# Causal self-attention with four heads taking turns at each block of queries, and earlier weight loads for the dense experts

## The chip, the cores and the metric

One core of one Trainium2 chip. The metric is the device time of one launch in microseconds (us), on the one core that the program uses. Lower is better.

## What is computed

The reference is a stack of four layers, each a cross-attention block and a feed-forward block, on x of shape (2, 1024, 256). Only two pieces are touched.

Layer 1 begins with a self-attention of 16 heads of width 32 over 1024 tokens, for each of the 2 batch rows. The mask is applied after the softmax: the row sum runs over all 1024 keys, and the kernel keeps the keys at and after the query (its right-hand triangle), as its loops `range(q, QB)` show.

```python
q = einsum('bsc,hcd->bhsd', xn, wq); k, v alike
a = softmax(einsum('bhsd,bhtd->bhst', q, k) * D**-0.5, axis=-1)
a = a * mask                       # causal mask on the softmax's result
o = einsum('bhst,bhtd->bhsd', a, v)
x_out = x + concat_heads(o) @ li1_w + li1_b
```

The feed-forward block of layer 0 has 8 experts. The kernel computes all 8 for each of 512 tokens and weights the results ("dense"): `inter = (up + 1) * gate * sigmoid(1.702 * gate)`, with gate and up from `x @ gate_up_proj`, and then `inter @ down_proj`.

## The kernel before, in words

The program is a sequence of stages. A stage opens with a barrier and fresh semaphores (`stage`, L52), and inside it each engine has a program of its own in a fixed order. Waits on semaphores tie the engines together. Nothing is reordered by a planner: what stands in an engine's program runs in that order.

**Self-attention** (`self_attention`, L1143). Q, K and V stand in SBUF: QT and KT turned (128 partitions hold 4 heads of 32 rows), V in rows. The 32 (batch row, head) pairs form 8 passes of 4 heads. A unit is one head and one block of 128 queries, and 32 units make a pass. Before, a pass runs head by head, and in a head over the 8 blocks q = 0 to 7.

In order to keep precision, DVE splits Q and K into high and low parts (`split`, four instructions for a pass), and SP copies them from SBUF to SBUF into stacks of 4 x 32 rows (`stack`: 8 DMAs for a head). A unit is then:

- PE `scores`: 128 queries against 1024 keys, two products of 512 columns, into one of two pairs of PSUM banks (L1217)
- DVE `maxima`: the row maximum over 1024 columns (L1304)
- ACT `exps`: exp of 1024 columns with the row sum (L1269), into `pr`
- POOL: the triangle mask on the diagonal block (L1205)
- PE `turn`: 8 - q transposes, up to four "near" ones into bank 4 (L1227) and the rest, "far", into bank 5 (L1233)
- ACT `copy_near` (L1278) and DVE `copy_far` (L1312): bank 4 and bank 5 to `pT` in SBUF
- PE `values`: 8 - q products (L1244), the turned probabilities (128 columns) as the stationary operand and 32 columns of V as the moving one
- DVE `normal`: a reciprocal and a scaling of 128 x 32 (L1317, L1319)

PE's order for unit n is scores(n+2), turn(n), values(n-1). Scores(n+2) waits for exp(n), since they share a pair of banks. ACT's order is exps(n+1), copy_near(n), and DVE's is maxima(n+2), copy_far(n), normal(n-1).

**Output projection** (`out_project`, L965). For each of 16 row blocks POOL gathers the 512 columns of a row block (L990), PE turns them in four transposes (L1003), ACT copies (L1032), PE multiplies by the weights (L1011), and DVE does three additions (L1058, L1062, L1066).

**Dense experts** (`layer0_ffn`, L2044). A loop of four turns takes two experts in each. SP waits at the head of each turn until all products of the turn before are done (`y_ready`) and then loads gate-up weights (512 KB) and down weights (256 KB) for both. PE runs `hidden` for both experts (L2141) and then `down` for both (L2150), and waits for a pair of loads with one semaphore for each expert (L2137).

```python
with sp.Fori(0, E // 2) as i:
    for e in range(2):
        sp.wait_ge(y_ready, after(2 * NT * i))
```

Of the kernel before, what the change touches and what calls it, by code (L numbers as in the profile page):

```python
# [37 lines left out]
def after(n):  # L38


    return n + START
# [1100 lines left out]

def self_attention(nc, k, QT, KT, V):  # L1143

# [3 lines left out]
    NB = BATCH * (16 // HG)  # L1151
    QT = QT[:, :, :].rearrange("p a n -> p (a n)")
    KT = KT[:, :, :].rearrange("p a n -> p (a n)")
    V = V[:, :, :, :].rearrange("p a t n -> p (a t n)")
    UNITS = [(h, q) for h in range(HG) for q in range(QB)]
    NU = len(UNITS)
    HALF = QB // 2
    NW = HG * HALF
    wide_before = lambda n: n // QB * HALF + min(n % QB, HALF)
    LOAD = 16 * 8  # L1160
    with ExitStack() as held:
        sb = tiles(nc, held)
        parts = sb("parts", [P, 4, SEQ])
        qst, kst = sb("qst", [P, 2, SEQ]), sb("kst", [P, 2, SEQ])
        pr = sb("pr", [P, 4, SEQ])
        pT = sb("pT", [P, 2, SEQ])
        neg = sb("neg", [P, 2])
        rs = sb("rs", [P, 4])
        inv = sb("inv", [P, 2])
        with stage(nc, "split_done", "even_stacked", "odd_stacked", "s_ready", "max_done", "exp_done", "masked",  # L1170
                   "near_turned", "near_copied", "far_turned", "far_copied", "o_ready", "inverse_done", "o_done") as (
                block, split_done, even_stacked, odd_stacked, s_ready, max_done, exp_done, masked,
                near_turned, near_copied, far_turned, far_copied, o_ready, inverse_done, o_done):
            stacked = (even_stacked, odd_stacked)

            @block.sync
            def _(sp):
                def stack(it, h):

                    r = slice(SH * (h % HG), SH * (h % HG + 1))  # L1180
                    for m, (qpart, kpart) in enumerate(((0, 2), (1, 2), (0, 3), (1, 3))):
                        to = slice(SH * m, SH * (m + 1))
                        sp.dma_start(qst[to, h % 2, :], parts[r, qpart, :]).then_inc(stacked[h % 2], 16)
                        sp.dma_start(kst[to, h % 2, :], parts[r, kpart, :]).then_inc(stacked[h % 2], 16)

                sp.wait_ge(split_done, after(4))
                stack(0, 0)
                stack(0, 1)
                with sp.Fori(0, NB - 1) as it:
                    for h in range(2, HG + 2):  # L1190


                        sp.wait_ge(max_done, after(it * NU + QB * (h - 1)))
                        stack(it, h)
# [1569 lines left out]
```

## Time and profile before

| | |
|---|---|
| median of 3 runs | 3672.36 us (3669.99 to 3673.28) |
| the profiled execution | 3669.99 us |
| its span, first to last instruction | 3668.2 us |
| mean granted TensorE clock | 0.858 |
| PE busy | 2816.7 us, 77% |
| DVE busy | 2214.5 us, 60% |
| ACT busy | 1282.8 us, 35% |

A busy share is an average over all stages. The stages run one after the other, so each stage has a bound of its own, and what a change there is worth is read from that stage's own rows. A matmul of float32 operands shows as two records each, and so do its weight loads. One line of a timeline holds neighbouring instructions of the same kind; its second number runs from the start of the first to the end of the last.

### The profile page before, as it was taken

Reading aid. Unit: us, or ns where it says so; the run is one execution under the profiler, and the core shown is the slowest. Engines: PE = TensorE matmul, PEld = TensorE weight load, DVE = VectorE, ACT = ScalarE, POOL = GpSimd, SP = SyncE. Lnnn points to the kernel's source line nnn. Section 1 sums busy time; section 2 is a strip of 40 time slices with the busy share of each in tenths; the row PEclk is TensorE's granted clock in tenths of the full one; section 3 lists DMA queues with packets and bytes.
Section 4 is the critical chain, followed back from the end, with each engine's and each line's share of the span. In section 5 each row is a group of like instructions: output and inputs, shape, how many; then the busy total and the mean of one; then the engine's idle time right before and its main releaser. Section 6 shows DMA issues by size and latency. Waiting matters only on the chain. (4 is left out here: it accounts for less than half of the span.)

```text
span 3668.2 us, 52708 instructions
## 1 busy us (share of the span) xinstructions
PE 2816.7 (77%) x16078; PEld 2309.8 (63%) x16078; DVE 2214.5 (60%) x4620; ACT 1282.8 (35%) x2563; POOL 712.6 (19%) x921
## 2 busy tenths in 40 slices
PE   6975979999997589762888387889698799786363
PEld 4842468888886458662888365458674498555363
DVE  4646468888876656651676465865466754653364
ACT  1410257776752123210332023545223453211231
POOL 1011011221231011203332301221101211100443
PEclk7987989999998789885889688999899999895677
DMA  0010022222210000012321201000000000100332
GB/s 31 5 47 25 18 58 57 57 57 57 57 31 25 9 6 8 25 58 93 109 77 52 63 3 58 1 12 0 31 1 18 1 1 6 48 3 26 127 107 76
DMA packets 70762, 141.50 MB, mean 39 GB/s; under 512 B 11889, under 2 KB 44649, under 8 KB 69481
## 3 DMA queue, kind: packets, MB, share of 16 engines
q1 hardware_dynamic: 66025, 127.31, 11.5%
q0 software_dynamic: 4608, 12.59, 1.1%
q8 instruction: 66, 1.08, 0.1%
q14 instruction: 63, 0.52, 0.0%
HBM read 81.08 MB, written 25.17 MB: 29 GB/s over the span
## 5 line engine op out<-in xcount | busy, mean ns | idle before, releaser
L299 PE MATMUL ps<-w2h,hh 128*128 128x256 f32 x896 | 272.7, 304 | 90.2 <-DVE hl L293 63.4
L1304 DVE TENSOR_REDUCE neg<-ps 128x1 f32<-128x1024 f32 x256 | 313.0, 1223 | 22.2 <-PE ps L1217 19.8
L299 PE MATMUL ps<-xh,w1h 128*128 128x512 f32 (+2 forms) x704 | 260.5, 370 | 80.5 <-ACT hw L2510 26.0
L1269 ACT ACTIVATE pr<-ps,neg 128x1024 f32<-128x1024 f32 x256 | 285.2, 1114 | 97.2 <-DVE neg L1304 96.6
L1244 PE MATMUL ps<-V,pT 128*128 (+1 forms) x2304 | 287.1, 271 | 4.2 <-ACT pT L1278 4.2
L1244 PEld LDWEIGHTS ps<-V,pT 128*128 128x128 f32 x2304 | 286.1, 197 | 6.4 <-ACT pT L1278 5.0
L300 PE MATMUL ps<-w2l,hh 128*128 128x256 f32 x896 | 263.0, 294 | 0.0
L301 PE MATMUL ps<-w2h,hl 128*128 128x256 f32 x896 | 262.5, 293 | 0.0
L300 PE MATMUL ps<-xl,w1h 128*128 128x512 f32 (+2 forms) x704 | 254.3, 361 | 0.0
L301 PE MATMUL ps<-xh,w1l 128*128 128x512 f32 (+2 forms) x704 | 252.9, 359 | 0.0
L299 PEld LDWEIGHTS ps<-w2h,hh 128*128 128x128 f32 x896 | 182.0, 203 | 104.3 <-issue 96.6
L1205 POOL TENSOR_TENSOR pr<-pr,upper 128x128 f32<-128x128 f32 x256 | 119.8, 468 | 621.8 <-ACT pr L1269 621.8
L1217 PE MATMUL ps<-kst,qst 128*128 128x512 f32 x512 | 197.0, 468 | 47.7 <-ACT pr L1269 32.9
L293 DVE TENSOR_TENSOR hl<-hw,hh 128x320 fp32r<-128x320 f32 (+3 forms) x304 | 223.1, 734 | 10.4
L242 PE MATMUL ps<-ident,xn 128*128 128x128 f32 x360 | 65.0, 339 | 194.6 <-DVE xn L208 151.9
L299 PEld LDWEIGHTS ps<-xh,w1h 128*128 128x128 f32 x704 | 141.7, 201 | 106.7 <-issue 44.1
L242 PEld LDWEIGHTS ps<-ident,xn 128*128 128x128 f32 x360 | 54.8, 179 | 210.6 <-issue 160.8
L300 PEld LDWEIGHTS ps<-w2l,hh 128*128 128x128 f32 x896 | 182.6, 204 | 0.0
L1708 PE MATMUL ps<-O,xT 128*128 128x512 f32 x384 | 175.7, 610 | 8.5 <-DMA O<-in_L_ffn_wqkv 8.5
L301 PEld LDWEIGHTS ps<-w2h,hl 128*128 128x128 f32 x896 | 181.9, 203 | 0.0
L1011 PE MATMUL ps<-ws,OT 128*128 128x256 f32 x640 | 161.7, 397 | 0.0
L1278 ACT ACTIVATE pT<-ps 128x512 f32<-128x512 f32 (+3 forms) x256 | 131.4, 513 | 73.4 <-PE ps L1227 73.0
(332 smaller groups left out, 6410.5 us busy)
## 6 DMA issues: line engine op xcount, KB each, us to landing
qst<-parts SPq DMA_DIRECT2D x128, 128.0 KB, 2.4
kst<-parts SPq DMA_DIRECT2D x128, 128.0 KB, 2.4
w1s<-in_L_ffn_c_fc SPq DMA_DIRECT2D x8, 1024.0 KB, 5.9
w2s<-in_L_ffn_c_proj SPq DMA_DIRECT2D x8, 1024.0 KB, 8.8
w1s<-in_L_ffn_w SPq DMA_DIRECT2D x8, 1024.0 KB, 7.0
w2s<-in_L_ffn_w SPq DMA_DIRECT2D x8, 1024.0 KB, 9.5
sent<-zeros SPq DMA_DIRECT2D x7, 1024.0 KB, 6.7
xs<-sent SPq DMA_DIRECT2D x8, 640.0 KB, 3.9
```

Of the source, the lines that this page charges most:

```text
L242: m = pe.transpose(psT[:, u // 2, (u % 2 * KD + c) * P:(u % 2 * KD + c + 1) * P], xn[:, u, c * P:(c + 1) * P], k.ident[:, :])
L293: return eng.tensor_tensor(low, whole, high.bitcast(F32), ALU.subtract)
L299: pe.matmul(out, lh, rh, start=start, stop=False)
L300: pe.matmul(out, lh, rl, start=False, stop=False)
L301: return pe.matmul(out, ll, rh, start=False, stop=stop)
L1011: mm = pe.matmul(k.ps[:, 2 + u, 0:D], OT[:, u, c * P:(c + 1) * P], ws[:, c, :], start=(c == 0), stop=(c == NB - 1))
L1217: mm = pe.matmul(k.ps[:, 2 * (n % 2) + j, :], qst[:, h % 2, q * P:(q + 1) * P].bitcast(F32R), kst[:, h % 2, j * 512:(j + 1) * 512].bitcast ...
L1244: mm = pe.matmul(k.ps[:, 6 + n % 2, 0:SH], pT[:, n % 2, (c - q) * P:(c - q + 1) * P], V[:, bass.ds((it * QB + c) * P + h * SH, SH)], start ...
L1269: act.activation(pr[:, n % 4, :], k.ps[:, 2 * (n % 2):2 * (n % 2) + 2, :].rearrange("p a n -> p (a n)"), ACT.Exp, bias=neg[:, n % 2:n % 2 ...
L1278: act.activation(pT[:, n % 2, 0:near], k.ps[:, 4, 0:near], ACT.Copy).then_inc(near_copied, 1)
L1304: dve.tensor_reduce(neg[:, n % 2:n % 2 + 1], k.ps[:, 2 * (n % 2):2 * (n % 2) + 2, :], AX.XY, ALU.max, negate=True).then_inc(max_done, 1)
L1708: mm = pe.matmul(out, xT[:, c, at:at + P], ws[:, c, j * LW:(j + 1) * LW], start=(c == 0), stop=(c == KD - 1))
```

## The change

In self-attention the four heads of a pass now take turns at a block of queries (q outside, head inside; four units of one q are a "quad"). Keys have a ring of five stacks (`kst`), queries are stacked in halves of a pass for all four heads (`qst`), and 48 DMAs are issued for a pass. The values products are collected: once for a quad, four heads together, V's 32 columns are the stationary operand and the turned probabilities (128 columns) are the moving one, and the four heads write partitions 0-31, 32-63, 64-95 and 96-127 of one bank. So the output stands turned. Reciprocals are spread to 128 x 128 on DVE, turned on PE, copied on ACT and multiplied on DVE once for a quad. The split of near and far transposes is by a table. `pr` and the high key part use the rows of `base` as scratch, and the loops over passes are written out.

The projection behind it (`out_project_turned`) multiplies QT as it stands, with no gathering, transposing and copying. In the dense experts each load waits only for the last reader of its own buffer.

The diff, cut to what is spoken of:

```diff
+    near = lambda q: (4, 4, 4, 3, 2, 2, 2, 1)[q]
+    far = lambda q: QB - q - near(q)
...
+                def stack_keys(m):
...
+                    for j, src in enumerate((parts[1][r, :], parts[1][r, :], low, low)):
+                        sp.dma_start(kst[SH * j:SH * (j + 1), m % KR, :], src).then_inc(keys_stacked[m % KR], 16)
+                def stack_queries(it, f):
...
+                        for j, src in enumerate((high, low, high, low)):
+                            sp.dma_start(qst[SH * j:SH * (j + 1), f, h, :], src).then_inc(queries_stacked[f], 16)
...
+                for it in range(1, NB):
+                    before = (it - 1) * NU
+                    sp.wait_ge(split_done, after(4 * it + 4))
+                    sp.wait_ge(s_ready, after(before + NU // 2))
+                    stack_queries(it, 0)
+                    for h in range(HG):
+                        m = it * HG + h
+                        if m >= KR:
+                            old = m - KR
+                            sp.wait_ge(s_ready, after(old // HG * NU + (QB - 1) * HG + old % HG + 1))
+                        stack_keys(m)
+                    sp.wait_ge(s_ready, after(before + NU))
+                    stack_queries(it, 1)
...
+                def scores(n):
+                    q, h, m = row_block(n), head(n), key_head(n)
                     if q == 0:
+                        pe.wait_ge(keys_stacked[m % KR], after(key_loads(m)))
+                    if h == 0 and q % (QB // 2) == 0:
+                        pe.wait_ge(queries_stacked[q // (QB // 2)], after(16 * 4 * HG * (n // NU + 1)))
+                    pe.wait_ge(exp_done, after(n - 1))
...
+                def values(Q):
+                    n, q, it = Q * HG, Q % QB, Q // QB
+                    pe.wait_ge(near_copied, after(n + HG))
+                    pe.wait_ge(far_copied, after(wide_before(n + HG)))
+                    pe.wait_ge(o_done, after(Q))
                     for c in range(q, QB):
-                        mm = pe.matmul(k.ps[:, 6 + n % 2, 0:SH], pT[:, n % 2, (c - q) * P:(c - q + 1) * P],
-                                       V[:, bass.ds((it * QB + c) * P + h * SH, SH)], start=(c == q), stop=(c == QB - 1))
+                        for h in range(HG):
+                            at = (it * QB + c) * P + h * SH
+                            mm = pe.matmul(k.ps[h * SH:(h + 1) * SH, 6, 0:P], V[:, at:at + SH],
+                                           pT[:, home(n + h) + c - q, :], start=(c == q), stop=(c == QB - 1))
...
+                for n in range(ALL):
+                    if n + 2 < ALL:
+                        scores(n + 2)
+                    turn(n)
+                    if n and head(n) == 0:
+                        turn_inverse(quad(n) - 1)
+                        values(quad(n) - 1)
...
+                def normal(Q):
+                    dve.wait_ge(o_ready, after(Q + 1))
+                    dve.wait_ge(inverse_copied, after(Q + 1))
+                    dve.tensor_tensor(QT[:, Q * P:(Q + 1) * P], k.ps[:, 6, 0:P], invT, ALU.mult).then_inc(o_done, 1)
...
+                for n in range(ALL):
+                    if n + 2 < ALL:
+                        maxima(n + 2)
+                    if n + NU < ALL and n % NU == 6 * HG - 4:
+                        split_high(n // NU + 1)
+                    if n + NU < ALL and n % NU == 6 * HG - 2:
+                        split_low(n // NU + 1)
+                    if far(row_block(n)):
+                        copy_far(n)
+                    if head(n) == HG - 1:
+                        inverse(quad(n))
+                    if n >= HG and head(n) == 1:
+                        normal(quad(n) - 1)
...
+def out_project_turned(nc, k, OT, w, brow, add_to, also):
...
+                        mm = pe.matmul(k.ps[:, t % 4, 0:D], OT[:, c, t * P:(t + 1) * P], ws[:, c, :],
+                                       start=(c == 0), stop=(c == NB - 1))
...
-                with sp.Fori(0, E // 2) as i:
+                for e in range(2):
+                    load_up(e, e)
+                    load_down(e, e)
+                with sp.Fori(0, E // 2 - 1) as i:
                     for e in range(2):
 
-                        sp.wait_ge(y_ready, after(2 * NT * i))
...
+                        sp.wait_ge(h_ready, after(2 * NF * i + NF * (e + 1)))
+                        load_up(2 * i + 2 + e, e)
+                    for e in range(2):
+                        sp.wait_ge(y_ready, after(2 * NT * i + NT * (e + 1)))
+                        load_down(2 * i + 2 + e, e)
...
-                    pe.wait_ge(w_loaded[e], after(32 * (i + 1)))
+                    pe.wait_ge(up_loaded[e], after(16 * (i + 1)))
...
+                    pe.wait_ge(down_loaded[e], after(16 * (i + 1)))
```

**PE in self-attention before**, two units in the middle of a head (q = 2 and q = 3): scores of the unit after the next, the transposes, then the values of the unit before. REGISTER_ALU rows only compute what a wait compares with.

```order
L1217 MATMUL ps<-kst,qst 128x512 x2
L1227 MATMUL ps<-ident,pr 128x128 x4
L1231 REGISTER_ALU
L1233 MATMUL ps<-ident,pr 128x128 x2
L1244 MATMUL ps<-V,pT 128x32 x7
L1215 REGISTER_ALU
L1217 MATMUL ps<-kst,qst 128x512 x2
L1227 MATMUL ps<-ident,pr 128x128 x4
L1231 REGISTER_ALU
L1233 MATMUL ps<-ident,pr 128x128
L1244 MATMUL ps<-V,pT 128x32 x6
```

**PE in self-attention after**, from the last unit of the first quad (q = 0) to the second unit of the next. L1249 is scores, L1260 far and L1266 near transposes (`base_rows` is the scratch that holds `pr`), L1273 turns the reciprocals, L1283 is values.

```order
L1249 MATMUL ps<-kst,qst 128x512 x2
L1260 MATMUL ps<-ident,base_rows 128x128 x4
L1266 MATMUL ps<-ident,base_rows 128x128 x4
L1249 MATMUL ps<-kst,qst 128x512 x2
L1260 MATMUL ps<-ident,base_rows 128x128 x3
L1266 MATMUL ps<-ident,base_rows 128x128 x4
L1273 MATMUL ps<-ident,KT 128x128
L1283 MATMUL ps<-pT,V 32x128 x32
L1249 MATMUL ps<-kst,qst 128x512 x2
L1260 MATMUL ps<-ident,base_rows 128x128 x3
L1266 MATMUL ps<-ident,base_rows 128x128 x4
```

What stood as 5 to 8 values products behind each unit now stands as 32 in one piece behind the first unit of the next quad, and scores of the unit after that stand behind them.

**SP's queue at a pass boundary after**: the last two of the 16 DMAs that stack queries for the first half of the next pass (the first of them waits for `split_done`), then the four key stacks, then the first of the 16 for the second half. Before, a head's 8 DMAs stood behind a wait of their own for the head two ahead.

```order
L1207 DMA qst<-q_high 32x512
L1207 DMA qst<-QT 32x512
L1198 DMA kst<-base_rows 32x1024 x2
L1198 DMA kst<-KT 32x1024 x2
L1198 DMA kst<-base_rows 32x1024 [waits s_ready]
L1198 DMA kst<-base_rows 32x1024
L1198 DMA kst<-KT 32x1024 x2
L1198 DMA kst<-base_rows 32x1024 [waits s_ready]
L1198 DMA kst<-base_rows 32x1024
L1198 DMA kst<-KT 32x1024 x2
L1198 DMA kst<-base_rows 32x1024 [waits s_ready]
L1198 DMA kst<-base_rows 32x1024
L1198 DMA kst<-KT 32x1024 x2
L1207 DMA qst<-q_high 32x512 [waits s_ready]
```

What the first scores of a pass need now stands behind 20 DMAs on this queue, where it was 8.

## Rows read from the trace of the kernel before

**Rows 1.** Page, part 1, and TensorE's granted clock in 40 slices of the span

```profile
PE 2816.7 (77%) x16078; PEld 2309.8 (63%) x16078; DVE 2214.5 (60%) x4620; ACT 1282.8 (35%) x2563; POOL 712.6 (19%) x921
...
PEclk7987989999998789885889688999899999895677
```

**Rows 2.** Busy time by stretch, self-attention: us, PE, PEld, DVE, ACT, POOL, granted clock, DMA

```profile
553.00:628.00 75.00, 69.73 (x502) 63.04 (x500) 60.79 (x118) 53.90 (x97) 15.02 (x32) 0.93 0.25 56
```

**Rows 3.** Groups of instructions, 478 to 1067: busy us, mean ns of one, idle before

```profile
L1304 DVE TENSOR_REDUCE neg<-ps 128x1 f32<-128x1024 f32 x256 | 313.0, 1223 | 22.2 <-PE ps L1217 19.8
L1244 PE MATMUL ps<-V,pT 128*128 (+1 forms) x2304 | 287.1, 271 | 4.2 <-ACT pT L1278 4.2
...
L1319 DVE TENSOR_SCALAR QT<-ps,inv 128x32 f32 (+1 forms) x254 | 63.7, 251 | 34.5 <-DVE inv L1317 11.0
```

**Rows 4.** Timeline, a heavy unit: start, length to the last end, engine, line

```profile
562.43 0.71 PE L1217 MATMUL ps<-kst,qst 128*128 128x512 f32 x2
...
562.97 0.60 PE L1227 MATMUL ps<-ident,pr 128*128 128x128 f32 x4
...
563.41 0.38 PE L1233 MATMUL ps<-ident,pr 128*128 128x128 f32 x2
...
563.62 1.65 PE L1244 MATMUL ps<-V,pT 128*128 x14
563.67 0.60 ACT L1278 ACTIVATE pT<-ps 128x512 f32<-128x512 f32 x1 [1.32 <-PE ps L1227]
564.31 0.41 DVE L1312 COPY pT<-ps 128x256 f32<-128x256 f32 x1
...
565.11 0.48 PE L1217 MATMUL ps<-kst,qst 128*128 128x512 f32 x1
```

**Rows 5.** Timeline, light units (q = 6 and 7)

```profile
573.18 1.11 ACT L1269 ACTIVATE pr<-ps,neg 128x1024 f32<-128x1024 f32 x1 [0.21 <-DVE neg L1304]
...
574.43 0.73 PE L1217 MATMUL ps<-kst,qst 128*128 128x512 f32 x2 [0.45 <-ACT pr L1269]
...
575.21 1.23 DVE L1304 TENSOR_REDUCE neg<-ps 128x1 f32<-128x1024 f32 x1
...
576.35 0.68 DVE L1312 COPY pT<-ps 128x512 f32<-128x512 f32 x1
576.47 1.12 ACT L1269 ACTIVATE pr<-ps,neg 128x1024 f32<-128x1024 f32 x1
```

**Rows 6.** One register instruction in each split: the pass's period

```profile
L1297 DVEq FUSED_REGOPS  x7: 53/53/53, 527.5 to 971.4; - x7
```

**Rows 7.** Timeline, float32 products of 512 columns in the projection stage before

```profile
439.44 5.31 PE L654 MATMUL ps<-wv,xT 128*128 128x512 f32 x12
```

**Rows 8.** SP's queue and PE at the start of self-attention

```profile
471.27 0.66 SPq L1183 DMA_DIRECT2D qst<-parts  x1
...
475.77 0.59 SPq L1184 DMA_DIRECT2D kst<-parts  x1
...
478.26 2.07 PE L1217 MATMUL ps<-kst,qst 128*128 128x512 f32 x4 [12.91 <-DMA kst<-parts]
```

**Rows 9.** Two of the split's four instructions: ns min/median/max

```profile
L1295 DVE TENSOR_SCALAR parts<-QT x8: 693/694/694, 467.6 to 971.2; 128x1024 int32 x7, 128x1024 int32<-128x1024 int32 x1
...
L1299 DVE TENSOR_TENSOR parts<-QT,parts x8: 1224/1226/1227, 468.9 to 972.8; 128x1024 f32<-128x1024 f32 x8
```

**Rows 10.** Timeline, PE just behind light units: four transposes

```profile
556.98 1.02 PE L1227 MATMUL ps<-ident,pr 128*128 128x128 f32 x4
```

**Rows 11.** Timeline, output projection: PE's rows of two neighbouring row blocks

```profile
1091.82 1.89 PE L1011 MATMUL ps<-ws,OT 128*128 128x256 f32 x8
...
1093.99 1.89 PE L1011 MATMUL ps<-ws,OT 128*128 128x256 f32 x8
```

**Rows 12.** Timeline, dense experts: the start of a turn of the loop

```profile
274.49 16.98 PE L2141 MATMUL ps<-xT,gu 128*128 128x512 f32 x32 [4.62 <-DMA dn<-in_L_ffn_down_proj]
281.35 0.75 DVE L2169 TENSOR_SCALAR gate<-ps,cols_sb 128x512 f32<-128x512 f32 x1 [10.84 <-PE ps L2141]
```

More of the change, by code:

```diff
@@ L1169, in self_attention @@
[L1169 to L1174, printed above, removed]
+        parts = (sb("q_high", [P, SEQ]), scratch[:, 3 * SEQ:4 * SEQ])
@@ L1176, in _ @@
             @block.sync
             def _(sp):
[L1178 to L1184, printed above, removed]
@@ L1246, in values @@
                     mm.then_inc(o_ready, 1)
-                def units(it, last):
-                    for n in range(NU):
-                        if n + 2 < NU or not last:
-                            scores(it, n + 2)
-                        turn(it, n)
-                        if n:
-                            values(it, n - 1)
-                    values(it, NU - 1)
-                scores(0, 0)
-                scores(0, 1)
-                with pe.Fori(0, NB - 1) as it:
-                    units(it, False)
@@ L1280, in units, with copy_near @@
-                def units(it, last):
-                    for n in range(NU):
-                        if n + 1 < NU or not last:
-                            exps(it, n + 1)
-                        copy_near(it, n)
-                exps(0, 0)
-                with act.Fori(0, NB - 1) as it:
-                    units(it, False)
-                units(NB - 1, True)
+                                   accum_out=rs[:, quad(n) % 2, head(n):head(n) + 1]).then_inc(exp_done, 1)
+                def copy_near(n):
+                    w = near(row_block(n)) * P
+                    if head(n) == 1:
+                        act.wait_ge(o_ready, after(quad(n)))
+                    act.wait_ge(near_turned, after(n + 1))
+                    act.activation(pT[:, home(n):home(n) + near(row_block(n)), :].rearrange("p a n -> p (a n)"),
+                                   k.ps[:, 4, 0:w], ACT.Copy).then_inc(near_copied, 1)
@@ new lines, in copy_inverse @@
+                def copy_inverse(Q):
+                    act.wait_ge(inverse_turned, after(Q + 1))
+                    act.wait_ge(o_done, after(Q))
+                    act.activation(invT, k.ps[:, 7, 0:P], ACT.Copy).then_inc(inverse_copied, 1)
+                exps(0)
+                for n in range(ALL):
+                    if n + 1 < ALL:
+                        exps(n + 1)
+                    copy_near(n)
+                    if n and head(n) == 0:
+                        copy_inverse(quad(n) - 1)
```

269 lines of the change are left out of this document (157 added, 112 removed).

## The prediction

> **What bounds the kernel now.** I read the page first. PE is busy 77% of the span and its granted clock differs from slice to slice [rows 1], so the stages have to be read apart. Self-attention is the stage that the change rewrites. By its stretches PE is busy 69.7 us of 75, DVE 60.8 and ACT 53.9, at a granted clock of 0.93 [rows 2]. The groups add the waits: the values products are the largest PE group (287 us in 2304 records) with almost no idle time before them, while each maximum on DVE takes 1.22 us [rows 3].
>
> How long PE really needs is seen in the starts of a heavy unit [rows 4]. Scores take 0.54 us (562.43 to 562.97), four transposes 0.44 (to 563.41, so 0.11 each), and 14 values records 1.49 (563.62 to 565.11), or 0.106 each. For a pass of 32 units that is 32 x 0.54 = 17.3, 144 transposes x 0.11 = 15.8 and 288 records x 0.106 = 30.5, in all 63.6 us. A pass lasts (971.4 - 527.5) / 6 = 74.0 us [rows 6]. The rest is a lower clock and the turns between light and heavy units. So PE sets the pace of the heavy units.
>
> Light units show another floor [rows 5]. Exp of a unit starts at 573.18, the scores that were waiting for its banks at 574.43, their maximum at 575.21, and their exp at 576.47. That is 3.29 us for two units, 1.65 each, a loop through all three engines. The change keeps this loop.
>
> **Self-attention, the steady pace.** For heavy units the same loop gets longer, since copy_near stands between two exps on ACT. From a maximum to the next but one: the transposes (0.11 each), the copy (0.60 for 512 columns, rows 4's ACT row), exp 1.11, scores 0.73, and 0.46 for latencies and semaphores, which I estimate from the gaps between the rows of the light units. For q = 0 this is (0.88 + 0.60 + 2.30) / 2 = 1.89 us a unit, for q = 1, 2, 3 it is 1.84, 1.78 and 1.67, and from q = 4 the floor of 1.65 holds. DVE needs no more: 1.15 for a maximum and 0.68 for the largest far copy. Four heads each: 4 x (1.89 + 1.84 + 1.78 + 1.67 + 4 x 1.65) = 55.1 us a pass.
>
> The split stays, 2 x 0.69 + 2 x 1.22 = 3.8 us of DVE time [rows 9]. Once for a quad DVE now has a reciprocal and a product of 128 x 128 in place of four small pairs, and ACT one more copy. No row has these forms. The nearest are 0.25 for 128 x 32 [rows 3] and 0.41 for a copy of 128 x 256 [rows 4]. I take 0.3 for each of DVE's, 4.8 us a pass, and let a third of it show, 1.5 (bounds 0 and 4.8). The transpose of the reciprocals, 0.11, goes with the values.
>
> **The values in one piece.** This decides the sign. Before, each product held 128 columns and moved 32. Now it holds 32 and moves 128. Float32 products of 512 columns take 5.31 / 12 = 0.44 us a record [rows 7], so a quarter of that, 0.107 after the last one's tail is taken off, is the price of a record of 128 columns if each runs alone. That is as much as before: nothing is gained unless the four heads, which use different columns of PE and write different partitions, run beside each other. Then a quarter of it is the lower bound, 0.027. No row here has such products. I take 0.030, near the lower end, because the operands of the four heads have nothing in common. For one key block of four heads (8 records) that is 0.24 us, with bounds 0.21 and 0.86.
>
> The Trainium skill, TensorEngine Tiling, section Tiling Modes, says that column tiles operate independently, but also that changing the mode drains the engine, which happens twice in a quad. TensorE: Matmul & The Clock Gate, Part 3, gives 2.38x for three column tiles. Carried over to four at the same efficiency that would be 0.034 a record, an estimate from the page, and 7 us more than my sum. No run here shows it yet.
>
> Where the piece stands costs more than its length. Behind it on PE are scores(n+3), and DVE's next maximum waits for them. In the loop above PE has about 0.45 us to spare there (0.3 until exp frees the banks and 0.15 before DVE would want them). So a piece of c key blocks costs 0.24c - 0.45. This shows for c = 8, 7, 6, 5 and 4: 30 x 0.24 - 2.25 = 5.0 us a pass. The pieces with c = 3, 2 and 1 fall into the next term.
>
> **The pass boundary.** SP issues DMAs 0.64 us apart, (475.77 - 471.27) / 7, and the last of 8 landed and was used at 478.26, 2.5 us after its start [rows 8]. A pass's first scores now need 20 DMAs, and they can only start when the low parts are split, which follows maximum 24 of the pass before. From the end of that maximum: 2.4 for the low split, 19 x 0.64 + 2.5 = 14.7 for the DMAs, then 0.73 + 1.22 for scores and maximum, 19.1 us. Eight units at 1.65 and the split would take 15.6. So 3.5 us show. The next three heads' keys follow at 4 x 0.64 = 2.56 each where the pace is 1.89, 2.0 more. I take 5.3 (bounds 0, if issues of half the bytes are quick, and 8). PE's queue is blocked in this wait, but ACT and DVE have nothing else to do either.
>
> The clock: just behind light units four transposes took 1.02 us in place of 0.60 [rows 10], so PE ran at its lower level there. The change has 12 light units in a row in each pass where there were 3 or 4. I add 1.5 us a pass (bounds 0 and 4).
>
> A pass: 55.1 + 3.8 + 1.5 + 5.0 + 5.3 + 1.5 = 72.2 against 74.0, so 8 x -1.8 = -14.4. The last pass has no boundary behind it, -5.3. At the start of the stage 12 more DMAs stand ahead of the first scores, 12 x 0.64 = +7.7. **Self-attention: -12.0 us.**
>
> **Output projection.** A row block takes 1093.99 - 1091.82 = 2.17 us [rows 11], in which PE's transposes alternate with its products. Without them 8 records of 256 columns remain, 8 x 0.214 = 1.71 us, and DVE's three additions fit beside them. 16 x 0.46 = **-7.4 us** (bounds -3, if DVE and the loads hold it, and -12).
>
> **Dense experts.** A turn starts with 4.62 us of waiting for loads, and PE is cold after it: the first gate on DVE starts at 281.35 [rows 12]. PE's last product before it ended at 274.49 - 4.62 = 269.87. With the weights there, 8 records of 0.43 follow and the gate starts at about 273.6, 7.7 us earlier. The new loads run beside DVE's chain of some 15 us and cost nothing; were this cover gone, the 4.62 would come back. Three turns, of which I count 7.0 each: **-21 us** (bounds 3 x 4.62 = -14, and -23).
>
> **Sum.** -12.0 - 7.4 - 21.0 = -40.4. The profiled execution took 3669.99 us, 2.4 below the median. 3672.4 - 40.4 = 3632, and I say 3631. A measurement of this kernel can tell about 0.2%, 7 us, from no change.
>
> **Rivals.**
> - *The four heads' products run one after another* (slower). The operands' price of 0.107 a record then holds. The pieces cost 30 x 0.86 - 2.25 = 23.5 a pass, 18.5 more, 148 in all, less 12 since PE keeps its clock: 3767 us. It turns slower than before from 0.24 + 40.4 / 240 = 0.41 us a key block, 0.051 a record. For it: all products in this trace run so. Chance 0.20.
> - *Two abreast.* Each product has two records for the same columns (2304 for 1152 products) [rows 3], and in program order the second has to wait for the first, so that only neighbours overlap: 0.43 a key block, 10.6 a pass, +45 us: 3676, with 3660 to 3692 around it. The Trainium skill, TensorE: Matmul & The Clock Gate, Part 3, says that matmuls keep program order in start and end, which would give this case. Chance 0.20.
> - *The boundary is covered and the clock stays up*: 7 x 5.3 + 12 less, 3582. Against it speaks the queue's even spacing in all passes. Chance 0.10.
> - *The clock falls for whole light stretches*: some 2.5 us more a pass, 3651. Chance 0.08.
> - The forecast, 3590 to 3665: 0.42.
>
> **How the numbers follow.** Faster: nearly all of the forecast, the third and fourth rivals and a quarter of the second, 0.60. Within 0.2%: 0.14. Slower: the first rival and the upper part of the second, 0.26. The range reaches from below the third rival to above the second and leaves out the first: 3575 to 3700.
>
> **What would show it.** Right: values records with starts about 0.03 apart; passes of 72 us; a wait of PE for DMA at each of seven boundaries, of 3 to 6 us; exps 1.65 apart in the light quads; no wait for loads in turns 2 to 4 of the experts; row blocks 1.7 apart in the projection. Wrong: values starts at 0.05 or more; ACT and DVE idle for 3 us or more behind each of the first quads; no wait for DMA at the boundaries.

## The result and the profile after

The change takes **3639.9 us** (median of 4 runs, 3638.02 to 3644.48) beside 3671.69 us for the kernel before, a ratio of 0.9911 (0.9896 to 0.9926): 31.8 us less, or 0.9%. Its profiled execution took 3640.7 us.

The page's busy shares and the granted clock in 40 slices, to be laid beside [rows 1]:

```profile
PE 2706.2 (74%) x16078; PEld 2107.0 (58%) x16078; DVE 2190.9 (60%) x4300; ACT 1265.3 (35%) x2611; POOL 705.2 (19%) x905
...
PEclk7987979888988789865999688999899899895677
```

PE lost 110 us of busy time and the kernel 29 us of span: PE gave up much that was not the bound any longer. In the stage of self-attention the clock is lower: three slices show 8 where 9 stood, and one 7 where 8 stood.

The groups of self-attention in the change (465 to 1045): busy us, mean ns, idle before, against [rows 3]:

```profile
L1352 DVE TENSOR_REDUCE neg<-ps 128x1 f32<-128x1024 f32 x256 | 308.8, 1206 | 129.6 <-PE ps L1249 127.5
...
L1249 PE MATMUL ps<-kst,qst 128*128 128x512 f32 x512 | 211.4, 498 | 74.6 <-DMA kst<-KT 52.5 <-ACT base_rows L1304 19.6
...
L1260 PE MATMUL ps<-ident,base_rows 128*128 128x128 f32 x448 | 89.9, 297 | 59.2 <-DVE pT L1362 54.7
...
L1283 PE MATMUL ps<-pT,V 128*32 128x128 f32 x2304 | 84.2, 294 | 0.0
...
L1368 DVE RECIPROCAL KT<-rs 128x128 f32<-128x128 f32 x64 | 60.3, 942 | 1.1 <-ACT base_rows L1304 1.1
```

Only the values products show as two records each here; transposes, and scores, whose operands the kernel reads as float32r, show as one. The values products (L1283) went from 287.1 us to 84.2. In their place stand waits: DVE's maxima wait 127.5 us for scores where it was 19.8, PE's scores wait 52.5 us for key DMAs, and its far transposes 54.7 us for DVE to empty bank 5. The reciprocal of 128 x 128 takes 0.94 us.

Where the stages begin and end is read from single lines' first and last starts. Of the change:

```profile
L1341 DVE TENSOR_SCALAR q_high<-QT x8: 676/677/694, 446.6 to 951.5; 128x1024 int32<-128x1024 int32 x8
...
L1249 PE MATMUL ps<-kst,qst x512: 387/490/797, 465.0 to 1039.4; 128*128 128x512 f32 x171
...
L1374 DVE TENSOR_TENSOR QT<-ps,KT x64: 275/280/292, 486.8 to 1044.7; 128x128 f32<-128x128 f32 x64
...
L1436 DVE TENSOR_TENSOR base_rows<-base_rows,y_rows x16: 424/425/427, 1054.3 to 1080.3; 128x256 f32<-128x256 f32 x16
```

And the last of self-attention and of the projection in the kernel before:

```profile
L1319 DVE TENSOR_SCALAR QT<-ps,inv x256: 250/251/253, 488.5 to 1067.6; 128x32 f32 x112, 128x32 f32<-128x32 f32 x16
...
L1066 DVE TENSOR_TENSOR base_rows<-base_rows,y_rows x16: 424/842/848, 1078.4 to 1110.8; - x16
```

With each last one's duration, self-attention ends at 1045.0 (1067.8 before). So the account by stage is:

| | before | change | difference | forecast |
|---|---|---|---|---|
| start to the first split | 467.6 | 446.6 | -21.0 | -21 |
| first split to first scores | 10.7 | 18.4 | +7.7 | +7.7 |
| first scores to the end of self-attention | 589.5 | 580.0 | -9.5 | -19.7 |
| to the last addition of the projection | 43.0 | 35.3 | -7.7 | -7.4 |
| the rest | 2557.4 | 2558.6 | +1.2 | 0 |
| span | 3668.2 | 3638.9 | -29.3 | -40.4 |

Four of five rows came within 1.2 us. The third is 10 us short.

Of the change's timeline (start, length, engine, line): the values of eight key blocks with the scores behind them, the first boundary between passes (PE's, DVE's and SP's rows), the start of an expert turn, the stage's last maximum and last product, and two row blocks of the projection:

```profile
482.55 1.95 PE L1283 MATMUL ps<-pT,V 128*32 128x128 f32 x64
484.43 0.73 PE L1249 MATMUL ps<-kst,qst 128*128 128x512 f32 x2
...
516.83 0.68 DVE L1341 TENSOR_SCALAR q_high<-QT 128x1024 int32<-128x1024 int32 x1
...
520.89 1.41 DVE L1348 TENSOR_TENSOR QT<-QT,q_high 128x1024 f32<-128x1024 f32 x1
...
522.22 1.21 DVE L1348 TENSOR_TENSOR KT<-KT,base_rows 128x1024 f32<-128x1024 f32 x1
...
523.46 0.51 SPq L1207 DMA_DIRECT2D qst<-q_high  x1
...
523.78 0.30 PE L1260 MATMUL ps<-ident,base_rows 128*128 128x128 f32 x1 [2.31 <-DVE pT L1362]
...
527.72 1.22 PE L1249 MATMUL ps<-kst,qst 128*128 128x512 f32 x2
...
537.83 0.50 PEld L1249 LDWEIGHTS ps<-kst,qst 128*128 128x128 f32 x2 [0.70 <-DMA kst<-KT]
...
540.70 1.22 PE L1249 MATMUL ps<-kst,qst 128*128 128x512 f32 x2 [1.43 <-DMA kst<-KT]
...
262.99 13.90 PE L2246 MATMUL ps<-xT,gu 128*128 128x512 f32 x32
...
1040.03 1.22 DVE L1352 TENSOR_REDUCE neg<-ps 128x1 f32<-128x1024 f32 x1 [1.65 <-PE ps L1249]
...
1044.70 0.29 DVE L1374 TENSOR_TENSOR QT<-ps,KT 128x128 f32<-128x128 f32 x1 [1.22 <-PE ps L1283]
...
1055.62 0.42 DVE L1434 TENSOR_TENSOR y_rows<-ps,y_rows 128x256 f32<-128x256 f32 x1 [0.54 <-PE ps L1422]
...
1057.35 0.42 DVE L1434 TENSOR_TENSOR y_rows<-ps,y_rows 128x256 f32<-128x256 f32 x1 [0.51 <-PE ps L1422]
```

64 records of 128 columns and the switch to the next scores take 484.43 - 482.55 = 1.88 us, at most 0.029 a record: four heads abreast. The boundary: while DVE makes the low parts (2.6 us), PE waits 2.31 us for a far copy that stands behind them; the scores of the next light units take 1.22 us for two records where they took 0.73; and SP's first DMA starts at 523.46, and the new pass's first scores, whose weight load waits 0.70 us for keys, at 537.83. The turn of the experts starts with no wait ([rows 12] had 4.62 us), and row blocks are 1.73 us apart (2.17 in [rows 11]).

### The profile page after: what moved, and what is told of

Same layout as the page of the kernel before. It is cut to its first block and busy times, and to the rows that moved or that the text cites. A ratio compares the mean times of both kernels' runs of the same rounds, so it can differ in the third digit from the quotient of the medians.

```text
span 3638.9 us, 50198 instructions
## 1 busy us (share of the span) xinstructions
PE 2706.2 (74%) x16078; PEld 2107.0 (58%) x16078; DVE 2190.9 (60%) x4300; ACT 1265.3 (35%) x2611; POOL 705.2 (19%) x905
## 5 line engine op out<-in xcount | busy, mean ns | idle before, releaser
L1352 DVE TENSOR_REDUCE neg<-ps 128x1 f32<-128x1024 f32 x256 | 308.8, 1206 | 129.6 <-PE ps L1249 127.5
L1304 ACT ACTIVATE base_rows<-ps,neg 128x1024 f32<-128x1024 f32 x256 | 284.9, 1113 | 69.2 <-DVE neg L1352 66.0
L1249 PE MATMUL ps<-kst,qst 128*128 128x512 f32 x512 | 211.4, 498 | 74.6 <-DMA kst<-KT 52.5
L1235 POOL TENSOR_TENSOR base_rows<-base_rows,upper 128x128 f32<-128x128 f32 x256 | 124.0, 484 | 616.0 <-ACT base_rows L1304 616.0
L242 PE MATMUL ps<-ident,xn 128*128 128x128 f32 x360 | 65.8, 341 | 194.8 <-DVE xn L208 153.1
L1249 PEld LDWEIGHTS ps<-kst,qst 128*128 128x128 f32 x512 | 87.5, 215 | 126.6 <-DMA kst<-KT 68.3
L1314 ACT ACTIVATE pT<-ps 128x512 f32<-128x512 f32 (+3 forms) x256 | 118.3, 462 | 106.1 <-PE ps L1266 104.0
L301 PEld LDWEIGHTS ps<-xh,w1l 128*128 128x128 f32 x704 | 140.6, 200 | 16.7
L300 PEld LDWEIGHTS ps<-xl,w1h 128*128 128x128 f32 x704 | 141.0, 200 | 15.1
```

The costliest lines, as they stand in the source:

```text
L242: m = pe.transpose(psT[:, u // 2, (u % 2 * KD + c) * P:(u % 2 * KD + c + 1) * P], xn[:, u, c * P:(c + 1) * P], k.ident[:, :])
L300: pe.matmul(out, lh, rl, start=False, stop=False)
L301: return pe.matmul(out, ll, rh, start=False, stop=stop)
L1235: pool.tensor_tensor(own, own, k.upper[:, :], ALU.mult).then_inc(masked, 1)
L1249: mm = pe.matmul(k.ps[:, 2 * (n % 2) + j, :], qst[:, q // (QB // 2), h, at:at + P].bitcast(F32R), kst[:, m % KR, j * 512:(j + 1) * 512].bi ...
L1304: act.activation(pr[:, n % 3, :], k.ps[:, 2 * (n % 2):2 * (n % 2) + 2, :].rearrange("p a n -> p (a n)"), ACT.Exp, bias=neg[:, n % 2:n % 2 ...
```

## The experiments

Each ratio is to the kernel before as it was measured beside that run. Its median was 3672.3 us for the runs with heads outside, full width, early split and small reciprocal, 3676.4 for short values, both together and the two experts' kernels, and 3673.9 for the two orders. Where runs of different groups are compared below, the gain of each on its own kernel before is used.

### Are the four heads' products side by side?

```diff
-                    for c in range(q, QB):
-                        for h in range(HG):
+                    for h in range(HG):
+                        for c in range(q, QB):
```

> Edit: in the values products of the change the head loop stands outside and the key blocks inside, so products of the same 32 columns follow each other and at most one boundary between heads can overlap. Nothing else moves. Theory (products of different column groups run side by side, which is why their records now start 0.027 us apart): records of one group start 0.107 apart, the largest piece of 64 records takes some 6.8 us in place of 1.9, a pass takes 18 us more and the whole 3640 + 8 x 18 = about 3780 us. Rival (one product of 32 columns is simply four times as quick, whatever its neighbours are): records stay 0.027 apart and the time stays at 3640.

**3749.65 us** (3747.9 to 3752.25), ratio 1.0209 (1.0193 to 1.0224): 110 us more than the change, where the theory said 140. The second way to take the neighbourhood away multiplies with all 128 columns of V, so that every product covers every column of PE:

```diff
-                            mm = pe.matmul(k.ps[h * SH:(h + 1) * SH, 6, 0:P], V[:, at:at + SH],
-                                           pT[...], start=(c == q), stop=(c == QB - 1))
+                            mm = pe.matmul(k.ps[:, 6, 0:P], V[:, at - h * SH:at - h * SH + P],
+                                           pT[...], start=(c == q and h == 0), stop=(c == QB - 1 and h == HG - 1))
```

> Edit: each values product uses all 128 columns of V as the stationary operand and writes all 128 partitions, the sum running over all four heads too, so the output is another one (heads are mixed); as many products as in the change, in the same place and order. Theory (the change gains from the four column groups alone): records 0.107 apart, about 3780 us as with the heads outside. Rival (the price is set by what moves, 128 columns, and no longer by the load of the stationary operand): 0.05 apart or less, under 3690 us.

One run, whose output mixes the heads: **3789.14 us**, near the theory's 3780. The same eight key blocks on PE with heads outside, and a piece of four (32 records):

```profile
481.39 5.96 PE L1283 MATMUL ps<-pT,V 128*32 128x128 f32 x64
487.27 0.73 PE L1249 MATMUL ps<-kst,qst 128*128 128x512 f32 x2
...
527.06 2.46 PE L1283 MATMUL ps<-pT,V 128*32 128x128 f32 x32
529.45 0.73 PE L1249 MATMUL ps<-kst,qst 128*128 128x512 f32 x2
```

and at full width:

```profile
480.54 7.32 PE L1283 MATMUL ps<-pT,V 128*128 128x128 f32 x64
487.62 0.70 PE L1249 MATMUL ps<-kst,qst 128*128 128x512 f32 x2
...
530.38 3.75 PE L1283 MATMUL ps<-pT,V 128*128 128x128 f32 x32
533.88 0.71 PE L1249 MATMUL ps<-kst,qst 128*128 128x512 f32 x2
```

From start to start, 64 records take 5.88 and 7.08 us, against 1.88 in the change, and 32 take 2.39 and 3.50, against 1.01 in the change (516.15 to 517.16). So one record more costs (5.88 - 2.39) / 32 = 0.109 us with heads outside, (7.08 - 3.50) / 32 = 0.112 at full width and (1.88 - 1.01) / 32 = 0.027 with four heads in turn: a quarter, as if all four ran abreast. With heads outside a whole piece is some 1.1 us shorter than its records at 0.109 each, which fits an overlap at the three borders between heads.

The instructions of the first are the same as the change's; only their order differs. So the overlap of neighbours in different column groups is shown, and that it is worth 110 us here: without it the change is 2% slower than the kernel before. The rival *one after another* had the right price for serial products (0.107) and the wrong behaviour.

### What the piece costs where it stands

First the split of the next pass's heads, for which SP's copies of it wait, is moved from the quad of q = 5 to that of q = 3:

```diff
-                    if n + NU < ALL and n % NU == 6 * HG - 4:
+                    if n + NU < ALL and n % NU == 4 * HG - 4:
                         split_high(n // NU + 1)
-                    if n + NU < ALL and n % NU == 6 * HG - 2:
+                    if n + NU < ALL and n % NU == 4 * HG - 2:
                         split_low(n // NU + 1)
```

> Edit: both halves of the split of the next pass stand 8 units earlier (behind units 12 and 14 of a pass, not 20 and 22). Theory (each pass starts late because 20 DMAs at 0.64 us follow the split): the wait of PE for stacks at the seven pass boundaries goes, 3 to 6 us each, and the keys of heads 2 to 4 no longer pace the first units: 25 to 40 us faster, 3600 to 3615. Rival (the wait only moves into another: DVE's split now lies in heavy quads where DVE has no slack, or the ring of keys limits): within 8 us of 3640.

**3610.11 us** (3609.3 to 3613.53), ratio 0.9831 (0.9817 to 0.9844), 30 less than the change, as the theory had it. The first start of its second split stands in the timeline:

```profile
499.71 0.68 DVE L1341 TENSOR_SCALAR q_high<-QT 128x1024 int32<-128x1024 int32 x1
```

and that of its last in the line's own view:

```profile
L1341 DVE TENSOR_SCALAR q_high<-QT x8: 675/676/693, 445.8 to 907.7; 128x1024 int32<-128x1024 int32 x8
```

So a pass lasts (907.7 - 499.7) / 6 = 68.0 us there. Upon it, values of the first key block of each unit alone:

```diff
-                    for c in range(q, QB):
+                    for c in range(q, q + 1):
...
-                                           pT[:, home(n + h) + c - q, :], start=(c == q), stop=(c == QB - 1))
+                                           pT[:, home(n + h) + c - q, :], start=True, stop=True)
```

> Edit: the earlier split, and each values piece cut to its first key block (8 records in every quad in place of 8 to 64), so the outputs of self-attention leave out the other key blocks. Theory (the piece holds up the next scores by its length less 0.45 us): 5 us a pass go, 3610 - 8 x 5 = about 3570. Rival (at 0.027 a record the piece is hidden): within 8 us of 3610.

**3582.14 us** (3580.03 to 3584.16), ratio 0.9747 (0.9732 to 0.9762), with outputs that leave out all other key blocks. It gains 94.2 us on its kernel before where the early split gained 62.2, so 32 us, 4.0 a pass. Its splits, and its timeline where a piece of one key block stands between transposes and scores:

```profile
L1341 DVE TENSOR_SCALAR q_high<-QT x8: 676/677/694, 444.8 to 880.5; 128x1024 int32<-128x1024 int32 x8
...
479.97 0.43 PE L1283 MATMUL ps<-pT,V 128*32 128x128 f32 x8
480.33 0.73 PE L1249 MATMUL ps<-kst,qst 128*128 128x512 f32 x2
```

The second split starts at 495.88, so a pass lasts (880.5 - 495.9) / 6 = 64.1 us, 3.9 less than 68.0. 0.36 us for 8 records and 1.88 for 64 give (1.88 - 0.36) / 56 = 0.027 a record and 0.14 us a piece that does not depend on its length. A key block thus costs 0.22 us. The 28 key blocks of a pass that are left out are 6.1 us of PE, and 4.0 of them showed. The gain of 32 us lies between the two expectations, 8 short of the theory's 40: the pieces, priced at 5.0 us a pass, cost 1.0 less. That this price goes as 0.24c - 0.45 was not tested.

### What the early split gives back

Each quad has one reciprocal on DVE, so their starts measure the quads. From start to start, in us:

| quad | change, first boundary | change, mean of the other six | early split, first | early split, mean of the other six |
|---|---|---|---|---|
| q = 5 | 9.99 | 9.99 | 7.66 | 7.66 |
| q = 6 | 9.01 | 8.17 | 7.24 | 7.24 |
| q = 7 | 9.21 | 10.47 | 7.36 | 7.09 |
| the next q = 0 | 10.39 | 10.18 | 8.53 | 9.26 |

The 2.3 of q = 5 is the split's own price, which the early split pays at q = 3 (10.58 in place of 8.23); it pays 1.0 more, in the mean, at q = 4, where its clock is the lower one in part (0.83). The other three quads are the gain, 5.5 us at the first boundary and 5.2 in the mean of the others. What differs is the wait for keys and the clock. The busy time by stretch of these quads (us, PE, PEld, DVE, ACT, POOL, granted clock, DMA), of the change at the first boundary:

```profile
524.88:533.89 9.01, 7.81 (x42) 4.81 (x42) 5.71 (x7) 6.21 (x13) 1.81 (x4) 0.50 0.42 103
533.89:543.10 9.21, 6.36 (x29) 3.19 (x28) 5.81 (x8) 5.98 (x13) 1.81 (x4) 0.50 0.86 197
543.10:553.49 10.39, 9.89 (x51) 6.92 (x51) 8.24 (x11) 7.02 (x14) 1.83 (x4) 0.74 0.52 124
```

of the change at the fourth boundary (q = 6 and 7):

```profile
741.96:750.49 8.53, 6.94 (x42) 4.27 (x41) 5.71 (x8) 6.22 (x14) 1.82 (x4) 0.70 0.39 94
750.49:760.93 10.44, 6.61 (x29) 3.18 (x27) 5.80 (x7) 6.09 (x13) 1.81 (x4) 0.50 0.80 183
```

and of the early split at the first:

```profile
524.55:531.79 7.24, 4.80 (x42) 2.88 (x40) 5.71 (x8) 5.96 (x13) 1.83 (x4) 1.00 0.26 58
531.79:539.15 7.36, 4.70 (x30) 2.56 (x30) 5.80 (x7) 5.65 (x13) 1.82 (x4) 0.87 0.77 178
539.15:547.68 8.53, 7.68 (x51) 5.60 (x49) 8.01 (x12) 6.85 (x13) 1.83 (x4) 0.91 0.42 103
```

0.50 is 1.2 GHz, 1.00 is 2.4 GHz. In the quad of q = 6 no DMA is waited for, and only the clock differs: the same 42 matmul records take 7.81 us in place of 4.80. It costs 1.8 us at the first boundary, but 0.9 in the mean of the other six, where that quad's granted clock was 0.63 to 0.87. The quads of q = 7 and 0 have both at once: the new pass's first scores stand in them and wait for keys (0.70 and 1.43 us in the rows above), at a clock of 0.50 to 0.84. So of the 5.2 us of a boundary 0.9 are the clock's alone, and how the other 4.3 divide is not shown.

At each of the seven boundaries PE stands idle for 2.31 us behind the low split, and the granted clock falls to 0.50 between 1.2 us before and 0.9 us after the end of that stretch. That the idle stretch makes it fall is argued from this place, not shown. The groups show the queue's part: scores wait for DMAs 52.5 us in the change and, with the early split,

```profile
L1249 PE MATMUL ps<-kst,qst 128*128 128x512 f32 x512 | 192.8, 459 | 69.2 <-ACT base_rows L1304 42.9 <-DMA kst<-KT 25.2
```

25.2 us, which is the start of the stage. (52.5 - 25.2) / 7 = 3.9 us of waiting at a boundary, of which less shows, since other waits overlap it. No kernel held the clock and kept the queue's wait.

### The reciprocal

```diff
-                    dve.reciprocal(inv, <the four row sums spread to 128 columns>)
+                    dve.reciprocal(ri[:, Q % 2, :], rs[:, Q % 2, :]).then_inc(small_done, 1)
+                    dve.wait_ge(small_done, after(Q + 1))
+                    dve.tensor_copy(inv, <ri's four columns spread to 128>)
```

> Edit: the reciprocal is taken of the 4 row sums (128 x 4) and a copy spreads them to 128 x 128, in place of a reciprocal of 128 x 128 that takes 0.94 us, 64 times. Theory (the reciprocal stands on the loop before the values piece, DVE then PE): 0.94 becomes about 0.16 + 0.1 + 0.25, some 0.4 less for each of 64 quads, of which most shows in heavy and light quads alike: 15 to 27 us faster, 3613 to 3625. Rival (it is hidden in PE's and ACT's part of the loop): within 4 us of 3640.

**3635.09 us** (3632.99 to 3637.72), ratio 0.9896 (0.9881 to 0.9911): only 5 less, so close that the two ratios' intervals overlap, and outside both expectations. Its groups (462 to 1036):

```profile
L1250 PE MATMUL ps<-kst,qst 128*128 128x512 f32 x512 | 208.3, 491 | 84.5 <-DMA kst<-KT 60.0 <-ACT base_rows L1305 21.8
...
L1371 DVE COPY KT<-ri 128x128 f32<-128x128 f32 x64 | 14.7, 229 | 2.2
L1369 DVE RECIPROCAL ri<-rs 128x4 f32<-128x4 f32 x64 | 10.7, 167 | 1.1 <-ACT base_rows L1305 1.1
```

0.94 became 0.17 + 0.23, so 0.55 us a quad and 35 us in all left DVE. But the wait for keys grew from 52.5 to 60.0 us, as if the light quads only ran up sooner against SP's queue. If that is the reason, more must show once the queue is out of the way. Both together:

> Edit: both the earlier split and the small reciprocal. Theory (the small reciprocal gained only 5 us since the wait for the stacks at the pass boundary took the rest back: PE's wait for these DMAs grew from 120.8 to 135 us in the trace's count over both PE rows): without that wait it shows in full, some 12 us more than the earlier split alone, 3595 to 3600. Rival (the reciprocal stands beside the loop): within 6 of 3610 less 5.

**3596.34 us** (3585.6 to 3610.87), ratio 0.9783 (0.9757 to 0.981), the widest spread of all runs, with the median in the theory's band. It gains 80.0 us on its kernel before, 17.8 more than the early split alone, where the reciprocal gave 5.4 on the change: 2.2 us a pass in place of 0.7. The traces agree: from the first scores to the end of self-attention it takes 529.7 us and the early split 548.2. The four maxima of a quad of q = 6 take 6.73 us where they took 7.24.

### Experts with and without self-attention

The kernel before with the new loads of the experts alone, and the change without them (the experts' stage as it stood):

```diff
                 with sp.Fori(0, E // 2) as i:
                     for e in range(2):
-                        sp.wait_ge(y_ready, after(2 * NT * i))
+                        sp.wait_ge(h_ready, after(2 * NF * i + NF * (e + 1)))
+                        load_up(2 * i + 2 + e, e)
...
+                        sp.wait_ge(y_ready, after(2 * NT * i + NT * (e + 1)))
+                        load_down(2 * i + 2 + e, e)
```

> Edit: the kernel before with the dense experts of the change and nothing else. Theory (the loads alone end PE's wait at the head of turns 2 to 4 and keep it warm): 3672 - 21 = 3651, within 3. Rival (part of it comes back, as the earlier loads change what follows): above 3657.

> Edit: the change with the dense experts as they were before, so self-attention and projection alone. Theory (the parts do not touch each other): 3640 + 21 = 3661, that is 3672 less about 3 for self-attention and 8 for the projection. Rival (self-attention gained by standing behind a warm stage): 3666 or more.

**3650.63 us** (3644.11 to 3658.25), ratio 0.9932 (0.9913 to 0.995), and **3664.21 us** (3662.13 to 3668.22), ratio 0.997 (0.9959 to 0.9982). They gain 25.7 and 12.2 us on their kernel before, and the change 31.8. So the experts' loads are worth 20 to 26 us of the change, three to four fifths, and self-attention with its projection 6 to 12. These two kernels also show how far single traces of the same stage differ: from the first scores to the end of self-attention the kernel before takes 589.5 us and, with the new loads, 591.8, and the change 580.0 and, without them, 574.8.

### Two orders that should have helped

The values moved from behind to ahead of a unit's transposes, upon the early split with the small reciprocal, so that the scores behind them are not held up:

```diff
-                    turn(n)
-                    if n and head(n) == 0:
+                    if n >= HG and head(n) == 1:
                         turn_inverse(quad(n) - 1)
                         values(quad(n) - 1)
+                    turn(n)
```

> The change with the early split and the small reciprocal, and in PE's order of a quad the turned reciprocals and the values of the quad before stand between the scores and the transposes of the quad's second unit (behind the transposes of the first before); ACT's copy of the turned reciprocals moves behind exp likewise. Before, the next scores stood right behind the piece, and those with their maximum and exp are the loop that sets the pace. Theory (the piece costs because scores wait for it): now only the transposes and copies of one unit wait for it, which have some slack of their own, so part of the 3.5 to 4 us that the pieces cost in a pass comes back, 1 to 2.5 us of it: 3577 to 3590 against 3596. Rival (ACT's order binds as well: the near copy that waits for late transposes stands ahead of the next exp, and the exp then comes as late as it would have behind late scores): within 6 us of 3596, 3590 to 3602. Above 3602 the slack is less than the piece and both are wrong.

**3595.4 us** (3593.24 to 3598.26), ratio 0.9788 (0.9774 to 0.9801), nothing gained, as the rival had it. A gain at the theory's lower end, 8 us, would hardly stand out from the 25 us over which the other kernel's runs spread, but the traces say the same: a pass takes 66.1 us where it took 65.8. PE, DVE and ACT around a piece of seven key blocks there:

```profile
491.58 1.74 PE L1284 MATMUL ps<-pT,V 128*32 128x128 f32 x56
...
493.80 0.42 DVE L1363 COPY pT<-ps 128x256 f32<-128x256 f32 x1 [0.87 <-PE ps L1261]
...
494.22 0.60 ACT L1315 ACTIVATE pT<-ps 128x512 f32<-128x512 f32 x1 [1.35 <-PE ps L1267]
...
494.63 1.22 DVE L1353 TENSOR_REDUCE neg<-ps 128x1 f32<-128x1024 f32 x1 [0.22 <-PE ps L1250]
```

and the same maximum in the kernel that it stands upon, with the values behind the transposes:

```profile
493.06 1.23 DVE L1353 TENSOR_REDUCE neg<-ps 128x1 f32<-128x1024 f32 x1 [1.64 <-PE ps L1250]
```

The maximum waits 0.22 us for scores in place of 1.64. But DVE now waits 0.87 us ahead of it for transposes, and ACT 1.35 us (1.19 before) ahead of the copy that stands before the next exp. From maximum to maximum the quad of q = 1 became shorter, 8.96 us for 9.14, and those of q = 3 and 6 longer, 8.25 for 7.98 and 6.92 for 6.73. The wait mostly changed its name.

Near transposes for more blocks, on the change itself:

```diff
-    near = lambda q: (4, 4, 4, 3, 2, 2, 2, 1)[q]
+    near = lambda q: (4, 4, 4, 4, 4, 3, 2, 1)[q]
```

> The change with the near table (4, 4, 4, 4, 4, 3, 2, 1) in place of (4, 4, 4, 3, 2, 2, 2, 1): ACT then copies a fourth block for q = 3 and a third and fourth for q = 4, a third for q = 5, and DVE has no far copies from q = 4 on (16 far copies a pass in place of 24, and for q = 3 one block in place of two). Theory (the pace is set by the loop maximum, exp, scores that ACT's near copies lengthen): ACT has up to 0.1 us more for each unit of q = 3 to 5 and DVE some 0.3 less, and the loop takes ACT's, so the time stays or grows by up to 8 us: 3638 to 3648. Rival (the far turn that waits for the far copy, 54.7 us of waits in the groups of the change's trace, is on the path): with eight of these a pass gone, 8 x 8 x 0.2 = 13 us back, 3622 to 3634.

**3635.87 us** (3630.06 to 3638.37), ratio 0.9891 (0.9876 to 0.9906), 4 less than the change, below the theory's band and above the rival's. The intervals of the two ratios overlap, so the gain is not clear of noise. Of its groups (464 to 1038):

```profile
L1249 PE MATMUL ps<-kst,qst 128*128 128x512 f32 x512 | 204.3, 483 | 100.3 <-DMA kst<-KT 65.1 <-ACT base_rows L1304 34.2
...
L1260 PE MATMUL ps<-ident,base_rows 128*128 128x128 f32 x320 | 63.2, 300 | 25.7 <-DVE pT L1362 24.2
```

The far transposes' wait fell from 54.7 to 24.2 us, and the wait for keys rose from 52.5 to 65.1. As with the reciprocal, the wait at the queue grew as another shrank. The change without the new loads, the same code in this stage, had 50.7, so both shifts are real; that the queue took the rest of the gain is argued, not shown. Whether more near blocks gain behind an early split was not tried.

## Why the prediction was right, and where it was off

The sign, the likeliest case and four of the account's five rows held: 3631 forecast, 3640 measured. Point by point:

- **Values.** Records were forecast 0.030 apart and are 0.027, and each piece has 0.14 us besides, which the sum did not have. The term that decided the sign was right. *Two abreast* fell: a key block's 8 records take 0.22 us, the price of two records alone, as if the four heads ran abreast and only the two records of one product followed each other. The Trainium skill, TensorE: Matmul & The Clock Gate, Part 3, led to 0.034 by carrying its 2.38x for three column tiles over to four. The trace shows 0.109 / 0.027 = 4.0x for four. Its rule that matmuls keep program order did not keep neighbours in other columns from overlapping.
- **The pieces behind their units** cost 4.0 us a pass where 5.0 was forecast.
- **The pass** is 72.45 us, (951.5 - 516.8) / 6 from the second split to the eighth, where 72.2 was forecast. That is closer than its terms, and so in part luck. The boundary and the clock were 5.3 and 1.5, together 6.8 (the boundary's own terms, 3.5 and 2.0, add up to 5.5). The early split gave back 72.45 - 68.0 = 4.4, or 5.2 without the 1.0 that it pays at q = 4. The pieces were 1.0 too dear and the reciprocal at least 0.7 too cheap. These errors add up to some 2 to 3 us too much, and yet the pass came out 0.25 longer than forecast, so 2 to 3 us of a pass stand in no term, and no run says which. The fourth rival, *the clock falls for whole light stretches*, happened at the first boundary alone (0.50 over q = 6 and 7). At the others the clock was low for parts of them.
- **The reciprocal** was taken as 0.3 us from a row of 128 x 32 of another operation, and took 0.94. On DVE it and the product are 9.8 us a pass, not 4.8. Of this 1.5 was let show; removing 0.55 of each reciprocal gave 0.7 us a pass, and 2.2 with the queue out of the way. In the light quads of the last pass maxima start at 1029.97 and 1037.21, 7.24 us for four where four loops of 1.65 are 6.6. With the small reciprocal it is 6.73: the loop was right, and the reciprocal lengthened it.
- **Far copies** were not priced as a wait: 54.7 us of PE's idle time behind them. Halving it changed little.
- **The last pass: the step that failed.** It was forecast as 5.3 us shorter for want of a boundary, with nothing for its end. From the first scores to the end the kernel before takes 589.5 us, 2.4 less than eight of its periods (591.9), so it too had a cheaper end, which I had not credited to it. The change takes 580.0, 0.4 more than eight of its own (579.6). Its last maximum starts at 1040.0 and the last product of DVE ends at 1045.0: exp, mask, copy, reciprocal and the last piece run with nothing beside them. The early split shows what this costs: no boundary of it has a wait for keys, and its 548.2 us are some 4 more than eight periods of 68.0. That is about the boundary that the last pass saves, so the two cancel. In place of -5.3 the ends gave +2.8, which is 8.1 off. A pass became 1.53 us shorter (72.45 against 73.98) where 1.8 was forecast, 8 x 0.27 = 2.1 off. Together that is self-attention: -1.8 where I had -12.0. Single traces can't place this to the us: the two kernels of the experiment on the experts run the same stage in 574.8 and 591.8 us, with ends of -1.9 and -0.2, so -1.7 there, still short of -5.3. The medians (31.8 us gained for 40.4 forecast, and 12.2 for 19.4 without the experts) put what is missing at 7 to 9 us.
- **Start, projection, experts**: +7.7, -7.7 and -21.0 where +7.7, -7.4 and -21 were forecast. In the projection 15 steps of 2.17 - 1.73 = 0.44 us are 6.6 of the 7.7. The experts were right in sum only: from turn to turn the loop takes 25.32, 22.44 and 22.44 us where it took 29.75, 29.90 and 30.38, so 4.4, 7.5 and 7.9 less and not three times 7.0, and 1.2 came elsewhere.

The large change in work moved the stage little: the values take 203 us less of PE, and the stage, with its longer start, is 2 us shorter. Maximum, exp and scores of one unit after another set the pace of light units in both kernels, and what was over became waits of PE and DVE for each other, for the split and for the queue.

The version with the early split and the small reciprocal beats both kernels: it gains 80.0 us on the kernel before measured beside it, and the change 31.8.

## What to carry to other kernels

Turning a product so that several heads fill different columns pays only if neighbours in program order use different columns: here the loop order alone was worth 110 us. When a saving gives back less than its size, look at which wait grew by the rest. Here the wait for SP's key copies grew by 7.5 and 12.6 us behind two such savings, and moving the split eight units ahead was worth more than either. And price a last pass in both kernels, with its drain, not only in the changed one.

## What was not expected of the hardware

- DVE's reciprocal costs by the column: 128 x 128 in 0.94 us, 128 x 4 in 0.17 and, in the kernel before, 128 x 1 in 0.16, so 6.2 ns a column, where the product of 128 x 128 takes 0.28 and a spread copy 0.23.
- Float32 products of 32 columns: 0.027 us a record with four heads in turn and 0.109 when one head's follow each other; at 128 columns it is 0.112. The fixed cost at the borders of a piece of the change is 0.14 us; the same sum for the pieces at full width, 7.08 - 64 x 0.112, leaves none.
- An idle stretch of PE of 2.31 us in the light part of a pass came with the lower clock at all seven boundaries. At the first it held through the next two quads, although PE was busy 7.81 of 9.01 us in one of them; at the others that quad's mean was 0.63 to 0.87.
- SP's DMAs start 0.63 us apart whether they carry 64 or 128 KB (527.17 to 527.81, and 1.26 for two DMAs of keys, from 534.78 to 536.04).
